# Nine zero matmuls behind the first half of x, in place of fourteen at once

### What is the reference?

```python
x = x + xattn(layernorm(x), ctx, ctx)      # stabilised mLSTM, 8 heads of 16, per-head layer norm
x = x + ffn(layernorm(x))                  # silu(gate) * up, then down

def fp4_linear(x, w):                      # every linear layer of ffn
    return einsum('bsk,nk->bsn', fp4_quant_dequant(x), fp4_quant_dequant(w))

def _mlstm_parallel_stabilized(q, k, v, igate_preact, fgate_preact):
    cs = jnp.cumsum(log_sigmoid(fgate_preact[..., 0]), axis=-1)
    fg_mat = cs[..., :, None] - cs[..., None, :]
    log_D = jnp.where(mask, fg_mat + igate_preact[..., 0][..., None, :], -jnp.inf)
    max_log_D = jnp.max(log_D, axis=-1, keepdims=True)
    C = jnp.einsum('bhsd,bhtd->bhst', q, k_scaled) * jnp.exp(log_D - max_log_D)
    normalizer = jnp.maximum(jnp.abs(jnp.sum(C, -1, keepdims=True)), jnp.exp(-max_log_D))
    return jnp.einsum('bhst,bhtd->bhsd', C / (normalizer + EPS), v)
```

### What does the change do?

`keep_warm` issues nine matmuls on zeros, and waits for the first half of x ahead of them, besides the wait for the zeros themselves. All else is unchanged.

```diff
-WARM = 14
+WARM = 9
...
             def keep_warm(count):
 
                 pe.wait_ge(s_warm, 1)
+                pe.wait_ge(s_x[0], 16)
                 for _ in range(count):
                     te.matmul(WARMUP[:], warm[:], warm[:].unsqueeze(1).broadcast_to([P, 4, P]), start=True, stop=True)
```

### What does the profiler show before the change?

How to read it: one execution, slowest core, us unless ns; L and a number is a source line. 1 busy time by engine, 2 the same in 40 slices (tenths; PEclk the granted TensorE clock), 3 DMA queues, 4 the chain that set the end, 5 groups by cost and what they waited for, 6 DMA issues and landing times.

```text
span 65.4 us, 1576 instructions; the slowest of 8 cores (64.5 to 65.4 us)
## 1 busy us (share of the span) xinstructions
PE 59.5 (91%) x490; PEld 42.9 (66%) x490; DVE 55.8 (85%) x195; ACT 45.8 (70%) x121; POOL 40.5 (62%) x65
## 2 busy tenths in 40 slices
PE   3999999989996999999999799998999978999950
PEld 1333689859884798878776346652556847979940
DVE  2959999699994895899998999999999999998630
ACT  5203479039899997973788679699697698899700
POOL 6991000055039699999999857047778989996000
PEclk9999999999999999999999999999999999999998
DMA  0499998300000000000000000000000000022031
GB/s 0 157 288 226 260 301 305 132 21 15 0 0 0 0 0 10 5 0 0 0 10 0 0 0 0 0 0 0 10 0 0 0 0 0 7 83 80 0 114 47
DMA packets 1880, 3.38 MB, mean 52 GB/s; under 512 B 208, under 2 KB 1104, under 8 KB 1872
## 3 DMA queue, kind: packets, MB, share of 16 engines
q1 hardware_dynamic: 1872, 3.29, 16.5%
HBM read 2.76 MB, written 0.52 MB: 50 GB/s over the span
## 4 chain that ended last, share of the span: by engine, by line
DVE 32%; PE 25%; DMA 14%; ACT 10%; issue 8%; SPq 4%; POOL 2%; ACTq 0%; DVEq 0%
DMA wall<-wts 14%; PE ps L1113 8%; PE ps L994 4%; DVE ps L839 4%; DVE ps L802 4%; DVE ps L844 3%; PE ps L1033 3%; PE ps L1101 2%; DVE ps L861 2%; PE ps L1009 2%; ACT vbd L468 2%; PE ps L1017 2%; PE ps L1012 2%; DVE ps L823 2%; DVE hs L867 2%
## 5 line engine op out<-in xcount | busy, mean ns | idle before, releaser
L994 PE MATMUL ps<-qbd,kTm 128*128 128x256 f32 x32 | 7.6, 379 | 0.0
L1113 PE MATMUL ps<-wdT,hqT 128*128 128x128 f32 x48 | 6.7, 279 | 0.9 <-ACT hqT L564 0.9
L399 POOL TENSOR_TENSOR hg<-hs,hw 128x352 bf16<-128x352 f32 x7 | 6.5, 930 | 1.2 <-DVE hs L867 0.7
L931 PE MATMUL ps<-warm 128*128 128x512 bf16 x14 | 6.1, 632 | 1.0 <-DVE warm L622 1.0
L1113 PEld LDWEIGHTS ps<-wdT,hqT 128*128 128x128 f32 x48 | 6.0, 191 | 1.6 <-ACT hqT L564 1.4
L757 DVE SCALAR_TENSOR_TENSOR C<-ps,D 128x512 f32<-128x512 f32 x8 | 5.3, 689 | 1.3 <-ACT D L490 1.1
L994 PEld LDWEIGHTS ps<-qbd,kTm 128*128 128x128 f32 x32 | 5.9, 191 | 0.7
L1084 PE MATMUL ps<-wT,xqT 128*128 128x352 f32 x16 | 6.2, 469 | 0.0
L1070 PE MATMUL ps<-wT,xqT 128*128 128x352 f32 x16 | 5.8, 466 | 0.2 <-ACT xqT L538 0.2
L490 ACT ACTIVATE D<-ps 128x512 f32<-128x512 f32 x8 | 4.6, 591 | 1.6 <-PE ps L1017 1.6
L344 POOL TENSOR_SCALAR wscale<-wmax 128x24 f32<-128x24 f32 x3 | 0.9, 302 | 7.8 <-DVE wmax L740 7.6
(11 more groups left out here) (135 smaller groups left out, 170.7 us busy)
## 6 DMA issues: line engine op xcount, KB each, us to landing
cb<-c SPq DMA_DIRECT2D x1, 840.0 KB, 10.7
wall<-wts SPq DMA_DIRECT2D x1, 576.0 KB, 9.1
x_all<-x SPq DMA_DIRECT2D x2, 256.0 KB, 3.6
ctx_T<-ctxT SPq DMA_DIRECT2D x2, 256.0 KB, 5.3
out<-out_sb SPq DMA_DIRECT2D x3, 128.0 KB, 1.9
pk<-pack SPq DMA_DIRECT2D x1, 128.0 KB, 3.7
cw<-centre SPq DMA_DIRECT2D x1, 128.0 KB, 6.4
out<-out_sb SPq DMA_DIRECT2D x2, 64.0 KB, 1.6
```

The costliest lines, as they stand in the source:

```text
L399: g.tensor_tensor(hg[t % RING][:, cut], hs[t % RING][:, cut], hw[t % RING][:, cut], ALU.subtract).then_inc(s_hg, 1)
L931: te.matmul(WARMUP[:], warm[:], warm[:].unsqueeze(1).broadcast_to([P, 4, P]), start=True, stop=True)
L994: mm = te.matmul(LG[t][:, b2 * 256:(b2 + 1) * 256], kTm[:, b].rearrange("p h s -> p (h s)"), qbd[:, b].rearrange("p a s -> p (a s)"), star ...
L1113: mm = te.matmul(DN[t], hqT[t % RING][:, c, :], wdT[:, c, :], start=(c == 0), stop=(i >= PE_ADDS and c == 2))
```

### How fast was the old version?

| | |
|---|---|
| time, median of 2 runs | 67.14 us (66.84 to 67.44) |
| profiled execution, its own time | 67.17 us |
| its span on the slowest core (core 2); all cores | 65.4 us; 64.5 to 65.4 us |
| tensor engine, matmuls busy | 59.5 us (91%) |
| vector engine busy | 55.8 us (85%) |
| scalar engine busy | 45.8 us (70%) |
| zero matmuls of `keep_warm` | 14, busy 6.1 us, mean 632 ns of one |
| granted TensorE clock, core 2 | 0.997 |

### What was expected?

The prediction took the first 13 us to decide: zeros delay the transposes of q by 1.3 us, less 0.58 us forgiven before `wmax`, about 0.7 us lost with nothing later giving it back; 67.9 us, range 66.9 to 69.1.

### Faster or slower?

Change in run time: +1.8%.

With nine zero matmuls behind the first half of x the kernel takes 68.22 us (median of 11 runs, 68.04 to 68.53). Before it took 66.98 us beside it (median of 10 runs, 66.72 to 67.44). The ratio is 1.0178, interval 1.0147 to 1.0209: slower by 1.2 us. Here and in the experiments, runs with some cores at a lower clock throughout, or over 1.5% above the fastest of the same kernel, are left out; of two of the experiments one run or none remains.

A forecast was written before the change was run, and what follows sets the result against it.

The forecast's parts named there:

- the start of the zeros moves by 3.2 us: Tensor engine, kernel start: zeros cannot start before the first half of x lands, about 4.2 us, where they started at 0.99.
- five fewer zeros give back only 2.1: Tensor engine: the five zero matmuls removed, at 0.43 us each, were worth 2.1 us against the later start.
- the sum: Nine zeros last to 8.1, the tenth to about 8.5; transposes 1.3 us later, less 0.58, moves `wmax` about 0.7 us.
- the shift of the copies of q into `qbd`: Vector engine: the copies wait for the transposes, some 1.3 us later; gate bias goes from 11.67 to about 13.0.
- The 0.58 us that was to be forgiven: Vector engine before `wmax` at 12.68: its 0.58 us wait for weights, landing at 12.66, absorbs part of the delay.
- a side case: Tensor engine: if the clock is still slow at the transposes, they and the gate products stretch; loss nears 1.7 us.
- The strongest rival: Clock rises near 6.9 as before; zeros end at 7.9, transposes 0.65 us late, the wait swallows nearly all: 67.2 us.

### Why was the prediction right, and where it was off?

**The main cause of the 1.2 us is that the tensor engine begins at 4.1 us and not at 0.99.** It then comes to its fast clock later, so the nine zeros behind x run at half pace on most of their way and keep the transposes of q until 7.5 to 8.35; where the clock is still slow, the transposes run slow too. Seven more zeros from 0.99 until x lands, with the wait and the nine left as they are, brought the time back to that of before (ratio 0.9975, interval 0.9923 to 1.0026, against 1.0178).

- **The direction held.** The prediction was slower, 67.9 us, on the ground that the start of the zeros moves by 3.2 us and five fewer zeros give back only 2.1. Measured: 68.22 us against 66.98. On the slowest core the first transposes started at 8.35; the sum had 8.5.
- **The size was too small**: 0.8 us forecast, 1.24 measured. The mis-sized term is the shift of the copies of q into `qbd`, and of the gate bias `gkv` behind them, put at 1.3 us. In the profiled pair, on the slowest core of each, it was 1.62 us (copies from 8.53 to 10.15, `gkv` from 11.67 to 13.29). The first transposes started only 1.16 us later (7.19 to 8.35), but they took 1.06 us and not 0.60, as the pace was still the slow one.
- **The 0.58 us that was to be forgiven was one core's.** The sum took off the time for which the vector engine had waited for the weights ahead of `wmax`, the step behind the gate bias, on the slowest core of before. In the profiled pair that came true: `wmax` moved by 0.95 us, from 12.68 to 13.63, 0.67 less than `gkv`. But in the same execution of before only one other core waited for the weights there (0.26 us), and the other six had none: on core 0, for one, `wmax` follows `gkv` directly at 11.98 and `gsb`, the step that adds the gates up, starts at 12.44. In the kernel after, the weights were there in time on every core. The medians of all runs differ by 1.24 us, the profiled pair by 0.94; executions of before without that wait on their slowest core would account for the rest, but no trace here shows one.

The timeline of the vector engine of the kernel before, core 0, shows it (no idle is noted ahead of `wmax`):

```profile
11.64 0.42 DVE L667 TENSOR_TENSOR gkv<-ps,pk 128x256 f32<-128x256 f32 x1
11.98 0.54 DVE L740 TENSOR_REDUCE wmax<-wall 128x24 f32<-128x384 f32 x1
12.44 0.42 DVE L673 TENSOR_TENSOR gsb<-ps,gkv 128x256 f32<-128x256 f32 x1
```

- **The clock was put down as a side case, and it decided the slowest core.** The prediction said that a slow clock at the transposes and gate products would bring the loss near 1.7 us, and its sum took the fast pace there. Six of eight cores had the fast pace by then, but the time is that of the slowest, and there the first four transposes and a zero behind them ran slow. The gate products already ran fast (six in 0.83 us), so the loss stayed under 1.7. With twenty zeros started at 0.99 the transposes of the slowest core were as late (8.36) but fast, and the kernel lost about 0.5 us (ratio 1.0072, interval 1.0015 to 1.0129). What is over, some 0.7 us, goes with the late clock; the split is a difference of two ratios and no sharper than their intervals. In the profiled executions of the changed kernel and of the one with twenty zeros `gsb` starts at 13.2 us on the average of the cores in both; they part on the slowest core, 14.09 against 13.65.
- **The strongest rival came on some cores only.** It had the clock rise near 6.9 as before, so that the last zeros run fast and nearly all is swallowed, for 67.2 us. On cores 4 and 2 the tenth zero came 3.25 and 3.24 us after the first, where it took 3.79 on the slowest core, and the first transposes started at 7.47 and 7.51; but their spans, 65.0 and 65.1 us, do not set the time.

Each half of the change loses alone: the wait with the fourteen zeros took 1.0294 of before, nine zeros without the wait 1.0148. In the latter the engine rested 1.5 to 2.5 us before the transposes, and on six of eight cores the granted clock then fell to 0.50. The two halves together lose less than the wait alone, as five fewer zeros stand behind it.

The Trainium skill, page "TensorE: Matmul & The Clock Gate", section "Wait — 56ns, not 53.3ns?", gives 426.7 ns from start to start of matmuls of 512 columns while the array is cold and 215.7 ns once it is warm. This case's trace agrees: the zeros come 0.42 to 0.43 us apart, and 0.22 us apart once the clock has risen (8.14 to 8.36 with twenty zeros).

### What carries over to other kernels?

Matmuls on zeros are worth what the clock does when real work arrives: start them as soon as the engine is free, and let them last until the data is there, no longer. A wait in front of them throws away the time in which the clock could have risen, and makes each of them take twice as long just where they stand in the way; too few of them leave a rest, and the clock may fall again. When the time is that of the slowest of eight cores, read the term on every core: a reserve that only one core shows, or a clock that most cores have, is not enough to carry the sum.

### What did the runs show of the hardware?

The moment at which the clock rises differs from core to core in one execution of one program. In the kernel before, the fourteen zeros, all started at 0.99, lasted 4.84 us on core 5 and 6.15 us on core 2. The timeline of the tensor engine of core 5:

```profile
0.99 4.84 PE L931 MATMUL ps<-warm 128*128 128x512 bf16 x14 [0.99 <-DVE warm L622]
```

The granted clock does not show the slow start. In the kernel after it reads 1.00 on core 1 while the pace is the slow one; a fall after a first rise is shown (0.50 from 9 to 11 us with nine zeros and no wait). For the start, only the distance between equal matmuls tells the level. The stretch from 4 to 8 us of core 1 of the kernel after (busy time of PE, PEld, DVE, ACT and POOL, then the granted clock, the DMA share and GB/s):

```profile
4.00:8.00 4.00, 3.87 (x10) 1.39 (x11) 3.98 (x24) 1.01 (x4) 1.17 (x7) 1.00 0.91 229
```

Clock 1.00 stands beside ten zeros that began within 3.87 us; at the 0.22 us of the fast pace ten take 2.2 us.

The length of a rest alone does not tell whether the clock falls. With nine zeros at once and no wait, core 4 rested 1.51 us and the granted clock fell to 0.50; core 1 rested 2.09 us and it stayed at 1.00.
